# Masked attention with all values made up front and the second pass two sequences behind the first, and a 4 MB weight load in eight pieces

## The edit

In the masked stage the values of all four sequences are made by TensorE right behind the query and key projections into banks 6 and 7, and VectorE puts them into four buffers (`VALUES = B`) before the loop. `LAG` becomes 8, so the loop has 25 turns instead of 22: turns 0 to 7 have first-pass work alone, 8 to 15 both, 16 to 24 second-pass work alone. The turning of the maxima comes behind the second-pass step of its turn. The patch pieces before the loop change places: the sum over lengths (`pe_ends`) goes behind the values, the statistics of `ctx` go one half ahead of the normalisation of `x` and one ahead of the biases, and `dve_hits` goes behind the values. The split of `ctx` in three parts (`context_part`, `context_rest`) moves from turns 8 and 12 to turns 17 and 19, and its six stores behind all small DMAs. GpSimd fills two more value buffers. In the unmasked stage one eighth of `l1v` is issued behind the small DMAs of each of the eight units.

```diff
-    LAG = SU + (3 if masked else 4)
+    LAG = 2 * STEPS if masked else SU + 4
...
-    VALUES_AT = 5 if masked else LAG - 1
+    VALUES_AT = LAG - 1
...
-    VA = [k.carve(F32, key_tiles, NH, SLOT) for _ in range(2)]
+    VALUES = B if masked else 2
+    VA = [k.carve(F32, key_tiles, NH, SLOT) for _ in range(VALUES)]
...
     def tensor(pe):
-        if masked:
-            ahead.pe_ends(pe)
         k.norm.tensor(pe, use, k.xn)
...
+        def values_of_ctx():
+            for t in range(NT):
+                for c in range(2):
+                    ins = pe.matmul(bank[6 + t // 4][:, t % 4 * P:(t % 4 + 1) * P], k.ctxT[:, c, t * P:(t + 1) * P],
+                                    W("v")[:, c, :], start=c == 0, stop=c == 1)
+                if t % TPB == TPB - 1:
+                    ins.then_inc(v_psum.semaphore, 1)
...
         if masked:
+            values_of_ctx()
+            ahead.pe_ends(pe)
             pe.wait_ge(*biased.at(4))
...
-            if i % SU == 0 and 0 < i <= ALL:
+            if not masked and i % SU == 0 and 0 < i <= ALL:
                 turn_maxima(i // SU - 1)
...
                 second_pass(*divmod(s, STEPS))
+            if masked and i % SU == 0 and 0 < i <= ALL:
+                turn_maxima(i // SU - 1)
...
-            if masked and i == 2 * STEPS:
+            if masked and i == ALL + 1:
                 context_part(0)
-            if masked and i == 3 * STEPS:
+            if masked and i == ALL + 3:
                 context_part(1)
...
-            if not masked and v == UNITS:
-                k.load_later(sp, ("l1v",))
-            if masked and v == UNITS * B - 2:
-                for i, ready in enumerate((c_part.at(1), c_part.at(2), c_rest.at(2))):
+            if not masked:
+                k.load_piece(sp, "l1v", v, UNITS * B)
+        if masked:
+            for i, ready in enumerate((c_part.at(1), c_part.at(2), c_rest.at(2))):
...
         def between(dve, chain):
-            ahead.dve_lens(dve, chain)
+            ahead.dve_statistics(dve, chain, 0)
...
         dve.wait_ge(k.weights[name], 16)
         if masked:
+            ahead.dve_lens(dve, chain)
+            ahead.dve_statistics(dve, chain, 1)
...
-        if masked:
-            ahead.dve_hits(dve, chain)
-            ahead.dve_statistics(dve, chain)
...
+        if masked:
+            dve.wait_ge(*fill_done.at(BUFS + 1))
+            for b in range(B):
+                values(b)
+            ahead.dve_hits(dve, chain)
...
-            if masked and i == ALL + 1:
-                dve.wait_ge(c_stored, 96)
             if i == ALL + 1:
                 chain.then(dve.tensor_tensor(k.x[:, :, :], ...
+        if masked:
+            dve.wait_ge(c_stored, 96)
         dve.wait_ge(*den_psum.at(1))
...
-        act.wait_ge(v_weights, 16)
+        act.wait_ge(v_weights, 16 * BLOCKS // 2)
...
+    def load_piece(sp, name, n, pieces):
+        region, at = WEIGHTS[name]
+        src = dram[name]
+        width = src.shape[1] // pieces
+        cols = slice(n * width, (n + 1) * width)
+        sp.dma_start(k.region[region][:, at + cols.start:at + cols.stop], src[:, cols]).then_inc(k.weights[name], 16)
```

More of the change, by code:

```diff
@@ L348, in values @@
                 tt = b * TPB + t
-                if masked:
[L350 to L355, removed]
+                ins = pe.matmul(bank[7][:, t * P:(t + 1) * P], k.xnT[:, tt * P:(tt + 1) * P], W("v"),
+                                start=True, stop=True)
             ins.then_inc(v_psum.semaphore, 1)
@@ L408, in weighted_values @@
             for j, h in enumerate(four(hg)):
-                ins = pe.matmul(bank[6][SLOT * j:SLOT * (j + 1), 0:S], VA[b % 2][:, kt, h, :],
+                ins = pe.matmul(bank[6][SLOT * j:SLOT * (j + 1), 0:S], VA[b % VALUES][:, kt, h, :],
                                 PT[g % 2][:, j * S:(j + 1) * S], start=kt == 0, stop=kt == key_tiles - 1,
@@ L418, in turn_maxima @@
                 pe.wait_ge(*maxima_read(v - 1))
-            made = ((v + 1) * SU - VALUES_AT - 1) // STEPS + 1
+            made = B if masked else ((v + 1) * SU - VALUES_AT - 1) // STEPS + 1
             if made > 0:
@@ L454, in tensor @@
                 weighted_values(*divmod(s - 1, STEPS))
-            if i % STEPS == VALUES_AT % STEPS and VALUES_AT <= i < ALL + VALUES_AT:
+            if not masked and i % STEPS == VALUES_AT % STEPS and VALUES_AT <= i < ALL + VALUES_AT:
                 values((i - VALUES_AT) // STEPS)
@@ L546, in scalar @@
                                ACT.Exp, scale=scale).then_inc(p2_exp.semaphore, 1)
+            if masked and i % SU == 0 and 0 < i <= ALL:
+                maxima(i // SU - 1)
             if s > 0 and s % key_tiles == 0:
@@ L591, in gpsimd @@
             pool.wait_ge(*rest.at(8))
-        for i in range(2):
+        for i in range(VALUES):
             pool.memset(VA[i][:, :, :, :], 0.0).then_inc(k.pool_chain, 1)
@@ L596, in gpsimd @@
         pool.wait_ge(k.pool_chain, k.pool_count)
-        pool.memset(VA[0][:, :, :, HD], 1.0)
-        pool.memset(VA[1][:, :, :, HD], 1.0).then_inc(fill_done.semaphore, 1)
+        for i in range(VALUES):
+            ins = pool.memset(VA[i][:, :, :, HD], 1.0)
+        ins.then_inc(fill_done.semaphore, 1)
         if masked:
@@ L722, in sync @@
                                  NMp[v % 2][i][side * n:(side + 1) * n, :]).then_inc(nm_loaded[v % 2].semaphore, 16)
-            if not masked and v == UNITS:
-                k.load_later(sp, ("l1v",))
-            if masked and v == UNITS * B - 2:
-                for i, ready in enumerate((c_part.at(1), c_part.at(2), c_rest.at(2))):
-                    sp.wait_ge(*ready)
-                    for row in K_ROWS[i]:
-                        store(sp, k.c_dram, 16, cp[i], row, slice(0, T)).then_inc(c_stored, 16)
+            if not masked:
+                k.load_piece(sp, "l1v", v, UNITS * B)
         if masked:
+            for i, ready in enumerate((c_part.at(1), c_part.at(2), c_rest.at(2))):
+                sp.wait_ge(*ready)
+                for row in K_ROWS[i]:
+                    store(sp, k.c_dram, 16, cp[i], row, slice(0, T)).then_inc(c_stored, 16)
             k.load_later(sp, ("l1x", "l1f", "l2f_small"))
@@ L767, in values @@
         def values(b):
[L768 to L774, removed]
+            dve.wait_ge(*v_psum.at(b // 2 * 2 + 2))
+            src = bank[6 + b // 2][:, b % 2 * TPB * P:(b % 2 + 1) * TPB * P]
+            tmp = vtmp[:, b % 2 * TPB * P:(b % 2 + 1) * TPB * P]
+            chain.then(dve.tensor_tensor(tmp.rearrange("p (t n) -> p t n", t=TPB), src.rearrange("p (t n) -> p t n", t=TPB),
                                          W("bv").unsqueeze(1).broadcast_to([P, TPB, P]), ALU.add))
@@ L777, in values @@
                 tt = b * TPB + t
-                ins = dve.tensor_scalar(VA[b % 2][:, t, :, 0:HD],
-                                        vtmp[:, t * P:(t + 1) * P].rearrange("p (h d) -> p h d", h=NH),
+                ins = dve.tensor_scalar(VA[b][:, t, :, 0:HD], tmp[:, t * P:(t + 1) * P].rearrange("p (h d) -> p h d", h=NH),
                                         k.mask_col[:, tt:tt + 1], None, ALU.mult)
             ins.then_inc(v_sb.semaphore, 1)
+        if masked:
[3 more added lines that the diff above has]
+            ahead.dve_hits(dve, chain)
         def row_maxima(b, n):
@@ L814, in vector @@
                 ahead.dve_take(dve)
-            if masked and i % STEPS == VALUES_AT % STEPS and VALUES_AT <= i < ALL + VALUES_AT:
-                values((i - VALUES_AT) // STEPS)
-            if masked and i == 2 * STEPS:
+            if masked and i == ALL + 1:
                 context_rest(0)
-            if masked and i == 3 * STEPS:
+            if masked and i == ALL + 3:
                 context_rest(1)
-            if masked and i == ALL + 1:
-                dve.wait_ge(c_stored, 96)
             if i == ALL + 1:
@@ L2133, in act_decays, with dve_statistics @@
             act.activation(self.decay[j], self.decay[j], ACT.Exp, scale=-DT).then_inc(self.decay_ready, 1)
-    def dve_statistics(self, dve, chain):
+    def dve_statistics(self, dve, chain, h):
         dve.wait_ge(self.k.ctx_loaded, 16)
-        for h in range(2):
-            self.k.norm_ctx.statistics(dve, chain, 0, self.k.ctx_sb, 1e-5, True, h, self.k.ctx_work)
+        self.k.norm_ctx.statistics(dve, chain, 0, self.k.ctx_sb, 1e-5, True, h, self.k.ctx_work)
     def dve_rows(self, dve, chain):
@@ L3221 @@
 REGION_B = 8192
-AHEAD_AT = 16200
+AHEAD_AT = 17400
 SPLIT = 4096
@@ L3296, in load_later @@
             k.load_weights(sp, dram, name)
+    def load_piece(sp, name, n, pieces):
[4 more added lines that the diff above has]
+        sp.dma_start(k.region[region][:, at + cols.start:at + cols.stop], src[:, cols]).then_inc(k.weights[name], 16)
     k.load_later = load_later
+    k.load_piece = load_piece
     k.prepare_mask = mask
```

## The program it belongs to

```
# stage 1 (changed): masked attention, 8 heads of 16, 4 sequences of 256 keys
src_trans = (ctx @ W_src.T + b_src) * src_mask[:, :, None]     # keys | values
tgt_trans = (x_normed @ W_tgt.T + b_tgt) * tgt_mask[:, :, None] # queries
scores = einsum('bthd,bshd->bhts', q, k) / sqrt(16)
scores = where(src_mask[:, None, None, :] == 0, -inf, scores)
attn = softmax(scores)
out = concat([x_normed, einsum('bhts,bshd->bthd', attn, v)]) @ W_out.T + b_out
# stage 2: four rounds of routed experts.  stage 3: attention, 16 heads of 8,
# over 256 context rows and 256 own rows.  stage 4: gated attention (SwitchHead);
# its 4 MB value weights are "l1v".  stages 5-8 follow unchanged.
```

## Baseline

| | |
|---|---|
| median of 3 executions | 1204.62 us (1202.22 to 1211.36) |
| span of the profiled execution (its own time was not kept apart) | 1202.7 us |
| mean granted TensorE clock | 0.917 |
| busy: PE, DVE, ACT, POOL | 87%, 67%, 55%, 32% |
| masked stage: first score matmul to the end of the last denominator matmul | 33.8 to 104.0 us |
| unmasked stage: `l1v` issued | 411.7 us |

### Profiler output for the unedited kernel

One profiled execution on the slowest core, in us unless ns is written; L12 is line 12 of the kernel. 1 busy time (PEld: TensorE's weight loads), 2 busy tenths in 40 slices (PEclk: granted clock), 3 DMA queues, 4 the chain that ended last, 5 costly groups with the idle time before them and its releaser, 6 DMA issues.

```text
span 1202.7 us, 18102 instructions
## 1 busy us (share of the span) xinstructions
PE 1047.4 (87%) x5942; PEld 735.0 (61%) x5942; DVE 811.3 (67%) x1977; ACT 665.8 (55%) x1640; POOL 387.2 (32%) x608
## 2 busy tenths in 40 slices
PE   3587899999976989878899999998699899999677
PEld 2345677777741333655667677776568566668565
DVE  5763588887866867258788777667755566665563
ACT  3253566666642757456677877777134466665121
POOL 5220112111111101034655657557300344443200
PEclk8687799999985989989899999999599999999779
DMA  6503000000004330030000000030600100000000
GB/s 217 111 10 104 1 1 6 9 1 1 1 26 145 132 91 3 1 140 1 1 1 1 1 1 1 1 140 1 251 1 2 72 2 1 2 1 2 1 1 18
DMA packets 26572, 45.08 MB, mean 37 GB/s; under 512 B 3536, under 2 KB 23792, under 8 KB 25200
## 3 DMA queue, kind: packets, MB, share of 16 engines
q1 hardware_dynamic: 23936, 41.57, 10.2%
q10 hardware_dynamic: 2544, 2.36, 0.6%
HBM read 36.94 MB, written 6.82 MB: 36 GB/s over the span
## 4 chain that ended last, share of the span: by engine, by line
PE 41%; ACT 9%; DVE 8%; issue 3%; POOL 2%; DMA 1%; DVEq 0%; SPq 0%; ACTq 0%; POOLq 0%
PE psum L1736 7%; ACT region_d L1802 4%; PE psum L2397 3%; PE psum L2450 3%; PE psum L2381 2%; ACT region_c L1819 2%; PE psum L2364 2%; PE psum L1773 2%; PE psum L1750 2%; PE psum L2359 2%; PE psum L2807 1%; PE psum L409 1%; PE psum L2356 1%; PE psum L2404 1%; PE psum L1053 1%
## 5 line engine op out<-in xcount | busy, mean ns | idle before, releaser
L1736 PE MATMUL psum<-gated_parts 128*128 128x512 f32 x768 | 198.8, 412 | 15.0 <-DVE region_d L1906 10.9
L1736 PEld LDWEIGHTS psum<-gated_parts 128*128 128x128 f32 x768 | 141.3, 192 | 68.3 <-DVE region_d L1906 30.9
L1987 POOL TENSOR_TENSOR region_d<-region_d 128x256 f32<-128x256 f32 x126 | 99.5, 790 | 114.4 <-DVE region_d L1906 114.0
L1434 ACT ACTIVATE rounds_work<-psum,region_c 128x512 f32<-128x512 f32 x128 | 87.0, 689 | 59.3 <-PE psum L1349 59.3
L787 DVE TENSOR_REDUCE work<-psum 128x1 f32<-128x512 f32 x128 | 81.8, 685 | 28.0 <-PE psum L365 26.4
L1359 PE MATMUL psum<-parts,split 128*128 128x512 f32 x384 | 97.6, 404 | 0.0
L1802 ACT ACTIVATE region_d<-psum,gated_work 128x128 f32<-128x128 f32 x256 | 75.8, 451 | 36.8 <-issue 26.2
L1349 PE MATMUL psum<-parts,split 128*128 128x512 f32 x384 | 94.4, 396 | 0.0
L1590 POOL CAST parts<-rounds_work 128x1024 fp32r<-128x1024 f32 x32 | 33.4, 1044 | 179.7 <-ACT rounds_work L1434 179.7
L1504 DVE TENSOR_TENSOR parts<-rounds_work,parts 128x1024 fp32r<-128x1024 f32 x64 | 77.5, 1223 | 20.3 <-POOL parts L1590 17.4
L1906 DVE SCALAR_TENSOR_TENSOR region_d<-psum,gated_work,region_d 128x128 f32<-128x128 f32 x256 | 71.4, 344 | 29.0 <-ACT region_d L1802 20.6
(11 more groups left out here) (433 smaller groups left out, 2189.4 us busy)
## 6 DMA issues: line engine op xcount, KB each, us to landing
region_a<-in_l1v SPq DMA_DIRECT2D x1, 4096.0 KB, 14.4
region_b_last<-in_l1o SPq DMA_DIRECT2D x1, 4096.0 KB, 12.4
region_a<-in_l2f SPq DMA_DIRECT2D x1, 4096.0 KB, 13.5
region_b_last<-in_l3f_small SPq DMA_DIRECT2D x1, 4096.0 KB, 19.8
region_a<-in_l3f SPq DMA_DIRECT2D x1, 2080.0 KB, 7.3
region_c<-in_l0f SPq DMA_DIRECT2D x1, 2076.0 KB, 12.2
region_c<-in_l3x SPq DMA_DIRECT2D x1, 2048.0 KB, 7.9
ctx_parts<-front_work SPq DMA_DIRECT2D x6, 256.0 KB, 3.8
```

The source lines that it names most:

```text
L1434: act.activation(H[g % 2][:, f, :], bank[f], ACT.Gelu_apprx_tanh, bias=W("b1")[:, (g % E) * FT + f:(g % E) * FT + f + 1]).then_inc(h_ready ...
L1736: ins = pe.matmul(bank[2 * (n % 2) + c], src[a][:, t * P:(t + 1) * P], weights[b][:, piece(c)], start=m == 0, stop=m == len(PASSES) - 1)
L1987: pool.tensor_tensor(tile[:, 0:2, :], tile[:, 0:2, :], tile[:, 2:4, :], ALU.add).then_inc(k.pool_chain, 1)
```

## Timing with the edit

Run time went down by 2.2%.

The changed kernel takes 1179.18 us (median of 4; 1175.87 to 1180.47) against 1206.09 us before (median of 4; 1202.22 to 1211.36): the ratio is 0.9775, with a 95% interval of 0.9751 to 0.9799, faster. The kernel before was measured once more beside it, which moved its median from 1204.62 to 1206.09 us. The profiled execution of the changed kernel took 1175.87 us, with a span of 1174.1 us.

The account below looks back on a forecast made before the run. No engine is full in the masked stage: its 70 us loop waits in turn for VectorE, the maxima's round trip and the queue. 1204.6 - 9 (masked) - 5 (unmasked load in pieces) = about 1190.5 us, range 1183 to 1200.

Parts of the forecast that it names:

- the values held up the loop: Masked stage: two value tensor_scalar took 2.90 us, TensorE waited 3.76; values move into the 15 us before the loop.
- turns 0 to 4 stay: Masked loop: turns 0 to 4 unchanged, to about 53.3 us, held by patch pieces; turns 5 to 7 done near 58.
- the term of the masked stage: Masked stage: 9 us less, give or take 4, from values and context split off VectorE and a longer lag.
- the forecast's own count of turns: Masked loop, counted turn by turn: near 58 us after turn 7, 76 after both-pass turns, 91 to 94 at the end.
- The eight turns with both passes: Masked loop: 2.2 us each, ending at 76 us; 23 us before, with three sets of values.
- the last eight steps: Masked loop: eight second-pass turns at 1.6 to 2.0 us, plus two ScalarE context splits of about 1 us: 91 to 94.
- the load in pieces saves 5 us: Unmasked stage: 512 KB pieces gone before the next small DMAs remove 3.50 us waiting and some 2 us half clock.
- The pieces were put at 1.8 us each: Unmasked stage: each 512 KB piece of l1v takes about 1.8 us, by 14.4/8, gone before the next unit's small DMAs.
- the parts add up: Whole kernel: masked and unmasked savings sum, 1204.6 - 9 - 5 = about 1190.5 us.
- the stages behind have no other edit: Stages behind unmasked attention: they start earlier and have no other edit; no term of their own in the sum.
- The way to the other side: Rival: l1v pieces delay the chain (14 us), emptier first turns keep TensorE's clock low; some 1218 us; slower by over 1% 0.05.

## Looking back

### Why the prediction was wrong, and what made the kernel faster

The main cause: in the masked stage TensorE works through one list in order, and three things held it there. The values were made inside the loop, by 32 matmuls of TensorE and by VectorE between the row maxima (one wait of 3.76 us). The split of ctx was done in the same turns. And the small DMAs that carry the maxima came late, because the second pass ran only 5 turns behind the first (waits of up to 1.95 us). With all three changed the stage became 16.6 us shorter. From the second turning of maxima to the last denominators it took 37.6 us instead of 53.5, and putting one thing back took back 6.5 us (the lag of 5), 8.2 (the values in the loop, together with the old order of the patch pieces and of the turning) or 8.1 (the split of ctx) of these 15.9; lengthening the lag alone gave 1.9, hardly more than the 1.3 us by which two traces of the old stage differ. Of the 15.9 us, 7.8 are idle time of TensorE, 5.4 are the values' matmuls, which now run before the loop where TensorE waits for the query parts anyway, and some 2.7 are the other matmuls at a higher clock (0.91 against 0.83). In device time the three kernels with one thing put back took 1188.8, 1189.8 and 1190.5 us, against 1179.2 with all and 1206.1 with none.

The second cause, in the unmasked stage, is that a 4 MB load stood in the queue in front of small DMAs that TensorE waited for: 3.50 us of waiting and some 3 us at the lower clock behind it. A third part, 5.1 us in the five stages behind, which no edit touches, has no shown cause.

What was forecast was 1190.5 us, within 1183 to 1200; measured were 1179.2 us. Point by point:

- That the values held up the loop and that the time before the loop had room for them: right. VectorE makes the four sets from 27.4 to 30.8 us, and the first maximum starts at 34.1 us (34.6 before).
- That turns 0 to 4 stay and turns 5 to 7 end near 58 us: right; the first second-pass step starts at 57.1.
- The step that failed is the term of the masked stage, "9 us less, give or take 4": measured were 16.1 us to the end of the loop, and 16.6 to the end of the stage. With 16.6 in its place the same sum gives 1182.9 us, just outside the range as well. The 9 us were less than the forecast's own count of turns, which ended the loop at 91 to 94 us and so 10 to 13 us earlier than 104.0; no reason was given for the difference. And the turns were cheaper than counted. The eight turns with both passes were put at 2.2 us each and took 2.04, so that the last eight steps began at 73.5 us and not at 76. Those were put at 1.6 to 2.0 us each plus 2 us for two ScalarE splits of ctx, 14.8 to 18 us; measured were 14.5 us, with steps 1.54 us apart. The two splits (1.04 us each) hid between exponentials, and the tail, whose clock was 0.68 before, ran at 1.00 throughout; the last two steps of the old tail, at half clock, had started 1.98 us apart (96.97 and 98.95 us). The sum priced the waits that it could see and let the clock that follows them stand.
- That the load in pieces saves 5 us (3.5 of waiting, some 2 of clock): the mechanism was right and the size too small. In the trace that it was read from, the load cost 6.5 us: 3.50 of waiting and 3.0 of half clock, not 2. And one trace was taken for the price. In three traces with the load in one piece the three units behind it took 6.5, 10.5 and 16.8 us longer than in pieces, all with a wait of 3.4 to 3.7 us; the rest is how long TensorE stayed at half clock (0.50 over 20 us in the worst). The pieces were put at 1.8 us each; the one issued at 407.53 us took 4.0 us from issue to landing, which was still in time. With the pieces alone the kernel took 0.993 of the time (0.9903 to 0.9957), some 8 us less.
- That the parts add up: not so. The masked part alone took 0.992 of the time (10.7 us less) and the pieces alone 0.993 (8.0 less), together 0.985; measured was 0.9775 (26.9 us less). Between the trace of the masked part alone and that of the whole change lie 17.1 us, 10.6 of them in the unmasked stage and some 5 behind it. Why the load in one piece cost 10.5 us there and 6.5 in the kernel before, behind waits of 3.68 and 3.50 us, is open.
- That the stages behind have no other edit, so nothing changes there: their five differ by 5.1 us in the two traces. They took 687.1 us with the masked part alone and 685.3 with the pieces alone. Each of the stretches that they can be cut in shifted by 1.7 to 3.0 us between the traces of all these kernels. Where they were shorter the granted clock was slightly higher (0.86 against 0.83 in the last stage). What starts them at another clock was not settled.
- The way to the other side, pieces that delay the small DMAs and a starved TensorE at half clock in the first turns (1218 us): its first half never showed. Its second did for a while (steps of 1.06 us until 62 us), and is why the granted clock from the second turning of maxima to the eighth is 0.86 even in the changed kernel (0.53 from 56.5 to 62.4 us, 1.00 behind it).

By the Trainium skill, "DMA: Bandwidth & Descriptors" ("Queues, rings and completion order"), each DMA engine takes the descriptors of a ring in order. The trace agrees: six DMAs of 2 KB issued behind the 4 MB on the same queue were waited for 3.50 us, and behind the 512 KB pieces the longest such wait was 1.08 us, which the kernel before had in the same place.

Not tried: eight pieces issued together in the old place, which would tell the cutting of the load from its spreading; and the old place of the turning of maxima, or the old order of the patch pieces, by itself, so that their share in the 8.2 us of the values is not known. Each kernel was traced in one execution.

### What to carry to other kernels

When one engine works through a list in order and several things stop it in turn, price them together: here each of three edits was worth 6.5 to 8.2 us of 15.9 when the other two stood, and the longer lag alone 1.9. Compare stretches that hold the same work: a longer lag also moves steps out of one stretch into the next. Time a wait of TensorE by the wait and by the half clock after it, and take the second from several executions, since it scatters: the kernel before ranged over 14 us (1199.5 to 1213.8), with the load in pieces alone it ranged over 6. Cut bulk loads that share a queue with small DMAs on the critical path and issue the pieces behind the small ones.

### What the runs showed of the hardware that was not expected

The clock can make small stops dear. With the split of ctx put back in the middle of the loop (3.1 us on VectorE) no wait of TensorE in those turns was longer than 1.6 us, yet its granted clock stayed at the lower level (1.2 GHz) from about 58 to 74 us, and the same matmuls took 5.6 us more; without that work it was back at the full level (2.4 GHz) from about 62 us. In both traces it had fallen by 58 us, behind a wait of 1.6 us and several of 0.2 to 0.5. That is one trace of each kernel, and that the split kept the clock low is read from the two, not tested by itself. The Trainium skill, "TensorE: Matmul & The Clock Gate" (Part 1), tells of a gate that lets TensorE run at half rate or full according to how busy it was lately; the steps of 1.06 and 0.60 us in these traces are such a pair. The lower level need not show as idle time, though. In the trace of the longer lag alone TensorE was busy all 20.00 us from 440 to 460, with its last wait for a DMA (3.41 us) ended at 431, and was granted 0.50, so the busy time in a row does not tell the level. And the second unit of the unmasked stage, with no wait for a DMA in it, took 12.0 to 12.1 us in five traces and 14.8 to 15.8 in the three others.

A tiny VectorE operation can take over eight times its time beside GpSimd. VectorE's timeline after the change:

```profile
61.40 2.39 DVE L819 TENSOR_TENSOR front_work<-front_work 8x128 bf16<-8x128 f32 x1
...
66.56 0.72 DVE L819 TENSOR_TENSOR front_work<-front_work 8x128 bf16<-8x128 f32 x1 [0.18 <-ACT front_work L568]
...
73.68 0.28 DVE L819 TENSOR_TENSOR front_work<-front_work 8x128 bf16<-8x128 f32 x1 [0.23 <-ACT front_work L568]
```

GpSimd's, at the first of these:

```profile
61.29 2.36 POOL L1626 TENSOR_TENSOR split<-region_c,split 128x1024 fp32r<-128x1024 f32 x1
```

The 8x128 subtraction that takes 0.28 us alone ended at 63.8 us, 0.1 us after GpSimd's operation that had begun just before it. The 2.90 us of the values' first pair of operations in the kernel before against 0.48 us in front of the loop fits the same reading: GpSimd's operation of its own split (line 1618) ran from 54.58 for 2.41 us. The other three pairs in that loop met no such operation and took 0.48 us each. By the Trainium skill, "SBUF — State Buffer" ("SBUF: two separate sides"), VectorE and GpSimd share a pair of ports that one of them holds for a whole instruction, for VectorE operations with two SBUF inputs or in a two-port mode; the trace agrees, and operations with an operand in PSUM (line 797, 0.6 us each) ran on unhindered. So part of what the values cost in the loop was where they met GpSimd, at the first of the four sets alone.
